# Edge encoding in file order, in the same steps as the row counts of a count matrix

**Profiler page.** How to read it: one execution, slowest core, us unless ns; L and a number is a source line. 1 busy time by engine, 2 the same in 40 slices (tenths; PEclk the granted TensorE clock), 3 DMA queues, 4 the chain that set the end, 5 groups by cost and what they waited for, 6 DMA issues and landing times. The chain is left out here.

```text
span 4084.0 us, 95883 instructions
## 1 busy us (share of the span) xinstructions
PE 3248.2 (80%) x24496; PEld 2884.2 (71%) x24496; DVE 2530.2 (62%) x7050; ACT 1697.4 (42%) x3622; POOL 1378.8 (34%) x1417
## 2 busy tenths in 40 slices
PE   1617688978883799999479999947999995299788
PEld 0405467855661599999359999944999994299566
DVE  4754444367785666666566666656666666697543
ACT  1414444044441355555225555522555552266000
POOL 0000000022221367667136766722677672000000
PEclk9555589989996899999789999978999997599889
DMA  0002266556661477777147777724777772221334
GB/s 26 1 4 104 95 218 214 169 174 221 222 229 49 145 214 215 214 213 215 48 132 215 214 214 213 215 65 121 214 214 214 214 214 69 71 87 55 134 131 155
DMA packets 380060, 627.88 MB, mean 154 GB/s; under 512 B 58352, under 2 KB 220635, under 8 KB 379863
## 3 DMA queue, kind: packets, MB, share of 16 engines
q1 hardware_dynamic: 311508, 419.28, 33.6%
q0 software_dynamic: 61280, 167.27, 13.2%
q10 hardware_dynamic: 7200, 40.50, 2.4%
HBM read 514.92 MB, written 111.93 MB: 153 GB/s over the span
## 5 line engine op out<-in xcount | busy, mean ns | idle before, releaser
L1394 POOL DMA_INDIRECT l_msg_got<-send_rows,l_msg_idx x1272 | 1219.4, 959 | 796.6 <-issue 523.3
L1489 PE MATMUL l_msg_ps<-l_w,l_msg_hid_t 128*128 128x128 f32 x4992 | 658.3, 274 | 0.0
L1529 ACT ACTIVATE l_msg_hid_t<-l_msg_ps 128x512 f32<-128x512 f32 x627 | 375.0, 598 | 646.0 <-PE l_msg_ps L1480 646.0
L1489 PEld LDWEIGHTS l_msg_ps<-l_w,l_msg_hid_t 128*128 128x128 f32 x4992 | 611.0, 191 | 0.0
L1474 PE MATMUL l_msg_ps<-l_msg_edge,l_we_h 128*128 128x256 f32 x2508 | 603.1, 303 | 0.0
L1422 DVE TENSOR_TENSOR l_msg_msg_b<-l_msg_ps,l_b 128x256 f32<-128x256 f32 x624 | 264.9, 424 | 331.8 <-PE l_msg_ps L1489 328.3
L1170 PE MATMUL l_spread_ps<-l_spread_parts,l_spread_at 125*125 125x384 bf16 x2500 | 433.0, 332 | 28.3 <-DMA l_spread_at<-a_cols 22.2
L1435 DVE TENSOR_TENSOR l_agg<-l_agg,l_msg_ps_a 125x256 f32 x627 | 263.9, 421 | 286.8 <-issue 286.8
L1474 PEld LDWEIGHTS l_msg_ps<-l_msg_edge,l_we_h 128*128 128x128 f32 x2508 | 429.9, 190 | 0.0
L1521 ACT CAST l_msg_near<-l_recv_hl 125x512 fp32r x630 | 390.9, 620 | 93.8 <-issue 40.1
L1468 PE MATMUL l_msg_ps<-ident,l_msg_got 128*128 128x128 f32 x2508 | 379.7, 274 | 48.0 <-DMA l_msg_got<-send_rows,l_msg_idx 48.0
(11 more groups left out here) (311 smaller groups left out, 5043.2 us busy)
## 6 DMA issues: line engine op xcount, KB each, us to landing
l_msg_edge<-edges SPq DMA_DIRECT2D x636, 256.0 KB
l_spread_at<-a_cols SPq DMA_DIRECT2D x75, 800.0 KB, 4.3
edges<-encode_both SPq DMA_DIRECT2D x114, 512.0 KB, 2.9
l_msg_rel_b<-rel_rows SPq DMA_DIRECT2D x636, 64.0 KB
encode_raw<-in_edge_attr SPq DMA_DIRECT2D x228, 128.0 KB, 2.2
l_msg_got<-send_rows,l_msg_idx POOLq DMA_INDIRECT x1272
a_cols<-l_spread_at ACTq DMA_DIRECT2D x25, 800.0 KB, 8.5
a_rows<-count_a_sb ACTq DMA_DIRECT2D x25, 782.0 KB, 3.3
```

Of the source, the lines that this page charges most:

```text
L1394: pool.indirect_dma_start(got[m][:, h, :], None, p_dram, bass.IndirectOffsetOnAxis(ap=idx[m][:, h:h + 1], axis=0)).then_inc(gathered[m], 16)
L1489: ins = nc.tensor.matmul(ps2[q][:, h, 0:D], hid_t[q][:, c, h * 128:(h + 1) * 128], M.w2[:, c, :], start=(c == 0), stop=(c == 1))
L1529: nc.scalar.activation(hid_t[q][:, :, :], ps1[q][:, :, :], ACT.Relu).then_inc(relu1, 1)
```

**Starting point.**

| what | value |
|---|---|
| time before, median of 3 runs | 4078.97 us (4077.5 to 4083.47) |
| profiled execution: time, span | 4085.75 us, 4084.0 us |
| TensorE matmul busy | 3248.2 us (80%) |
| VectorE busy | 2530.2 us (62%) |
| ScalarE busy | 1697.4 us (42%) |
| GpSimd busy | 1378.8 us (34%) |
| mean granted TensorE clock | 0.884 |

**Reference program.**

```python
edge_index = jnp.stack([src, dst])
h = relu(layernorm(x)); x = x + L0(h, edge_index)          # GCN, two convolutions
h = relu(layernorm(x)); x = x + L1(h, edge_attr, src, dst) # message passing
h = relu(layernorm(x)); x = x + L2(h, edge_index)          # hypergraph attention
h = relu(layernorm(x)); x = x + L3(h, edge_index)          # GCN, two convolutions

# L1:
e = layer_norm(gelu(edges @ w_edge + b_edge), scale, offset)
for l in range(3):
    m = relu(concat([n[senders], n[receivers], e]) @ msg_w1[l] + msg_b1[l])
    m = relu(m @ msg_w2[l] + msg_b2[l])
    agg = segment_sum(m, receivers)
    n = n + layer_norm(concat([n, agg]) @ upd_w[l] + upd_b[l])
```

**Modification.**

`encode_and_count` replaces `encode_edges` and does most of what `count_edges` did. It runs 100 steps, four for each window. A step encodes 500 edges in file order (four tiles of 125) and counts 6, 6, 6 or 8 of the sender classes of its window (25, and a column of padding). Its one-hot tiles are [128, 128, 8]. Encoded edges are stored as [128, 2, 50000] in file order, and the message loops read 256 edges from the group's first edge on, with an address loaded into a register. `count_edges` becomes `recount_edges`, which redoes all 25 windows when more than one pass is needed and one window (`again` = 1) otherwise. The stage runs ahead of L0.

```diff
+            nc.vector.tensor_scalar(K.again[:, :], passes_i[:, :], float(W - 1), 1.0, ALU.mult, ALU.add).then_inc(passed, 1)
...
-def count_edges(nc, ctx, K, cells, a_dram):
+def recount_edges(nc, ctx, K, cells, a_dram):
...
-            with sp.Fori(0, W) as w:
+            with sp.Fori(0, again(sp)) as w:
...
-def encode_edges(nc, ctx, K, attr, attr_by_window, w_edge, b_edge, edges):
+def encode_and_count(nc, ctx, K, attr, attr_by_window, w_edge, b_edge, edges, cells, a_dram):
     B = 4
-    CHUNKS = TILES // B
+    FIRST, COUNT = (0, 6, 12, 18), (6, 6, 6, 8)
...
-                    for k in range(B // 2):
-                        first = sp.value_load(K.first_of[0:1, bass.ds((c * (B // 2) + k).value, 1)], min_val=0, max_val=E - G)
-                        sp.dma_start(raw[m][:, 2 * k:2 * k + 2, :],
-                                     table[bass.ds(first, G), :].rearrange("(t l) d -> l t d", l=128)).then_inc(raw_in[m], 16)
+                    sp.dma_start(raw[m][:, :, :], table[bass.ds((c * ROWS).value, ROWS), :].rearrange("(k l) d -> l k d", l=TILE)).then_inc(raw_in[m], 16)
...
+            def store_counts(c, m, n):
+                at_least(sp, taken, c + 1)
+                width = min(COUNT[m] * R, NP - FIRST[m] * R)
+                sp.dma_start(a_dram[bass.ds(n.value, 1), :, FIRST[m] * R:FIRST[m] * R + width].rearrange("a p n -> p (a n)"),
+                             a_sb[m][:, 0:width]).then_inc(a_out[m], 16)
...
+            def count(c, m, n):
+                b = m % 2
+                at_least(pe, hot, c * 2 + 2)
+                at_least(pe, taken, c)
+                per = COUNT[m] // 2
+                for k in range(COUNT[m]):
+                    ins = nc.tensor.matmul(ps_c[:, k // per, (k % per) * R:(k % per + 1) * R], oh_r[b][:, :, k], oh_s[b][:, 0:R, k],
+                                           start=(k % per == 0), stop=(k % per == per - 1), skip_group_check=True)
+                ins.then_inc(counted, 1)
...
-            pipeline(pe, CHUNKS, [(1, transpose_in), (0, linear), (-2, transpose_back)])
+            pipeline(pe, STEPS, [(1, transpose_in), (0, count), (0, linear), (-3, transpose_back)])
...
-            pipeline(act, CHUNKS, [(1, copy_in), (0, gelu), (-3, copy_high)])
+            pipeline(act, STEPS, [(1, copy_in), (0, take_counts), (0, gelu), (-4, copy_high)])
...
+                    spot = cell[:, bass.ds(n.value, 1), at_k:at_k + COUNT[m]].to_broadcast([128, rows, COUNT[m]])
+                    nc.vector.tensor_tensor(oh[b][:, 0:rows, 0:COUNT[m]], K.number[:, 0:rows, 0:COUNT[m]], spot, ALU.is_equal).then_inc(hot, 1)
...
-            pipeline(dve, CHUNKS, [(0, take_stats), (-3, take_low), (0, take_moments), (-1, normalise(0)), (0, take_variance),
-                                   (-1, normalise(1))])
+            pipeline(dve, STEPS, [(1, one_hots(0)), (0, take_stats), (1, one_hots(1)), (0, take_moments), (-1, normalise(0)),
+                                  (0, take_variance), (-1, normalise(1)), (-4, take_low)])
...
-                sp.dma_start(edge[m][:, :, :, :].rearrange("p t c l -> p (t c l)").bitcast(F32),
-                             edges[:, bass.ds((g * 2).value, 2), :, :].rearrange("p t c l -> p (t c l)")).then_inc(e_in[m], 16)
+                sp.sem_inc(asked, 1)
+                begin = sp.value_load(K.first_of[0:1, bass.ds(g.value, 1)], min_val=0, max_val=E - G)
+                sp.dma_start(edge[m][:, :, :].bitcast(F32), edges[:, :, bass.ds(begin, G)]).then_inc(e_in[m], 16)
...
-    edges = nc.dram_tensor("edges", (D, TILES, 2, 128), F32, kind="Internal").ap()
+    edges = nc.dram_tensor("edges", (D, 2, E), F32, kind="Internal").ap()
...
-            count_edges(nc, ctx, K, cells, a_dram)
+            encode_and_count(nc, ctx, K, io["edge_attr_128"], by_window[2], io["L1_gnn_w_edge"], io["L1_gnn_b_edge"], edges, cells, a_dram)
+            recount_edges(nc, ctx, K, cells, a_dram)
```

More of the change, by code:

```diff
@@ L198, in __init__ @@
         self.win_of = sb("win_of", [128, 1 + GROUPS], I32)
-        self.deg, self.dinv = sb("deg", [128, W, 3]), sb("dinv", [R, W])
+        self.deg, self.dinv = sb("deg", [128, W, 4]), sb("dinv", [R, W])
         self.x, self.mean, self.rstd = sb("x", [R, W, D]), sb("mean", [R, W]), sb("rstd", [R, W])
         self.iota_i, self.number = sb("iota_i", [128, G], I32, sorting), sb("number", [128, 128, SPAN], BF16, sorting)
-        self.passes = sb("passes", [1, 1], I32, sorting)
+        self.passes, self.again = sb("passes", [1, 1], I32, sorting), sb("again", [1, 1], I32, sorting)
         self.below16, self.lift = sb("below16", [128, 128], BF16, sorting), sb("lift", [57, CLASSES, 128], BF16, sorting)
@@ L476 @@
 MAX_PASSES = -(-E // 128)
+STEPS = 4 * W
+ROWS = E // STEPS
+TILE = ROWS // 4
+assert TILE * 4 * STEPS == E and TILE <= 128
 assert SPAN * SLABS == TILES and SPAN % 2 == 0
@@ L576, in _ @@
             link(nc.vector.tensor_scalar(passes_i[:, :], passes_i[:, :], 7, None, ALU.logical_shift_right))
-            nc.vector.tensor_scalar(K.passes[:, :], passes_i[:, :], 1, None, ALU.max).then_inc(passed, 1)
+            link(nc.vector.tensor_scalar(K.passes[:, :], passes_i[:, :], 1, None, ALU.max))
+            link(nc.vector.tensor_scalar(passes_i[:, :], K.passes[:, :], 2.0, 1.0, ALU.min, ALU.subtract))
+            nc.vector.tensor_scalar(K.again[:, :], passes_i[:, :], float(W - 1), 1.0, ALU.mult, ALU.add).then_inc(passed, 1)
             for k, number in enumerate((row, rel)):
@@ L662, in _ @@
             sp.sem_inc(saved, 1)
-def count_edges(nc, ctx, K, cells, a_dram):
-    BANKS = ((0, 2), (2, 2), (4, 3))
+def recount_edges(nc, ctx, K, cells, a_dram):
+    BANKS = ((0, 2), (2, 2), (4, 2), (6, 1))
     PER = CHUNK // R
[L670 to L673, removed]
+    with Part(nc, "recount", ctx) as p:
+        cell = p.sb("cell", [128, CELL], BF16)
+        oh_s, oh_r = p.sb("oh_s", [128, R, CLASSES + 1], BF16), p.sb("oh_r", [128, 128, CLASSES + 1], BF16)
+        a_sb = p.sb("a_sb", [128, 7 * CHUNK], BF16)
         zeros = p.sb("zeros", [128, CHUNK], BF16)
         ps = p.ps("ps", [128, 7, 512])
[L676 to L680, removed]
+        cell_in, cell_used, asked, hot, cleared, counted, taken, stored = (
+            p.sem(n) for n in ("cell_in", "cell_used", "asked", "hot", "cleared", "counted", "taken", "stored"))
         block = p.block()
@@ L684, in passes, with again @@
             return eng.value_load(K.passes[0:1, 0:1], min_val=1, max_val=MAX_PASSES)
+        def again(eng):
+            return eng.value_load(K.again[0:1, 0:1], min_val=1, max_val=W)
         @block.sync
@@ L693, in _ @@
                     sp.sem_inc(asked, 1)
[L694 to L697, removed]
+                    sp.dma_start(cell[:, :], cells[bass.ds(q, 1), :, bass.ds(w * CELL, CELL)].rearrange("a p n -> p (a n)")).then_inc(cell_in, 16)
         @block.vector
@@ L701, in _ @@
             nc.vector.memset(zeros[:, :], 0.0).then_inc(cleared, 1)
-            dve.sem_inc(cell_used, 4)
+            dve.sem_inc(cell_used, 1)
             n = passes(dve)
-            with dve.Fori(0, n * W) as i:
-                dve.wait_ge(cell_ready, i + 1)
-                dve.wait_ge(counted[-1], i + 1)
+            with dve.Fori(0, again(dve) * n) as i:
+                dve.wait_ge(cell_in, i * 16 + 16)
+                dve.wait_ge(counted, i + 1)
                 for k, (oh, rows) in enumerate(((oh_s, R), (oh_r, 128))):
-                    spot = cell[:, bass.ds(i & 3, 1), k * (CLASSES + 1):(k + 1) * (CLASSES + 1)].to_broadcast([128, rows, CLASSES + 1])
-                    nc.vector.tensor_tensor(at(oh, i & 1).rearrange("p (r c) -> p r c", c=CLASSES + 1),
-                                            K.number[:, 0:rows, 0:CLASSES + 1], spot, ALU.is_equal).then_inc(hot, 1)
+                    spot = cell[:, k * (CLASSES + 1):(k + 1) * (CLASSES + 1)].unsqueeze(1).to_broadcast([128, rows, CLASSES + 1])
+                    nc.vector.tensor_tensor(oh[:, :, :], K.number[:, 0:rows, 0:CLASSES + 1], spot, ALU.is_equal).then_inc(hot, 1)
                 dve.wait_ge(hot, i * 2 + 2)
@@ L718, in _ @@
                 nc.tensor.matmul(ps[:, bank, 0:CHUNK], zeros[:, 0:128], zeros[:, :], start=True, stop=True, skip_group_check=True)
-            pe.sem_inc(counted[-1], 2)
+            pe.sem_inc(counted, 1)
             n = passes(pe)
[L721 to L725, removed]
+            with pe.Fori(0, again(pe)) as w:
+                pe.wait_ge(taken, w * len(BANKS) + 1)
+                for bank in range(7):
+                    nc.tensor.matmul(ps[:, bank, 0:1], zeros[:, 0:128], zeros[:, 0:1], start=True, stop=False, skip_group_check=True)
                 with pe.Fori(0, n) as q:
@@ L728, in _ @@
                     pe.wait_ge(hot, i * 2 + 2)
[L729 to L735, removed]
+                    for c in range(CLASSES):
+                        at_c = (c % PER) * R
+                        ins = nc.tensor.matmul(ps[:, c // PER, at_c:at_c + R], oh_r[:, :, c], oh_s[:, :, c],
```

(120 more changed lines are left out.)

**Effect.** Run time went up by 2.1%.

The kernel takes 4166.26 us (median of 4 runs, 4161.31 to 4167.72) where the kernel before took 4080.91 us beside it (median of 4): a ratio of 1.0208, 95% interval 1.019 to 1.0225. It is slower by some 85 us. The profiled execution has a span of 4165.9 us and a mean granted clock of 0.842.

What follows compares the result with a forecast made beforehand. The prediction added engine work per step (VectorE about 3.9 us, TensorE 3.75) and took 4.25 us with waits. Counting and encoding fall from 620 to about 465 us, less 15 us given back in messages: 3,939 us, range 3,880 to 4,015.

Steps and rivals of the forecast that it cites:

- With the waits that remain I take 4.25 us a step: New encode-and-count stage: each of 100 steps takes 4.25 us including remaining waits, 425 us plus 15 us of ramps.
- TensorE 3.75 us: New stage: TensorE's work per step, 3.05 us plus 6.25 count matmuls, 3.75 us in all.
- VectorE 3.9 us: New stage: VectorE's work per step, 2.9 us a chunk plus about 1.0 us of one-hots, about 3.9 us.
- The full clock was assumed for the new stage: New stage: count matmuls were sized at the full clock of the earlier encoding stage.
- 0.1 to 0.12 us at the full clock: New stage: time of one count matmul, taken from about 0.19 us at clock 0.5 (14.7 us for 76).
- The one-hots at 1.0 us a step: New stage, VectorE: four narrower pairs of one-hots should come to about 1.0 us a step.
- The recount at 25 us: Separate recount, run once for one window: start, 26 matmuls, four evictions and one exposed store, 25 us.
- The 15 us for the message loops: Message loops: allowance of 15 us for 1 KB unaligned edge pieces and register loads, most expected to hide.
- The way to the other side that was named: Doubled pieces slow message gathers, half-rate one-hots make steps 5.3 us: 4,165 us; slower by over 0.2% had chance 0.08.

**Why the prediction was wrong.**

The forecast was 3,939 us with a range of 3,880 to 4,015, and the kernel took 4,166.

The main cause of the outcome is a ring of waits, closed by the place of one VectorE instruction, with count matmuls in it that cost more than twice what was forecast. The one-hot tile of the receivers for the next step stands behind the statistics of the present one (for its normalisation), which wait for its GELU, which waits for its linear map; the next step's count matmuls wait for that one-hot, and the next linear map stands behind them on TensorE. So steps that were meant to overlap follow each other in a ring, and most of them ran at TensorE's half clock. With that tile written ahead of the statistics and nothing else changed, the kernel took 3958.4 us instead of 4166.3, inside the forecast range and faster than the kernel before.

It takes both, the ring and the dear count matmuls. The matmuls became cheap when they read adjacent columns of the same one-hot tiles, in a kernel whose counts are then not those of the edges. Times in us:

| | receiver one-hot behind the statistics | receiver one-hot ahead of them |
|---|---|---|
| operand columns 16 bytes apart | 4166.3 | 3958.4 |
| adjacent operand columns | 3978.5 | 3947.9 |

Either mend alone brings the time into the forecast range, 208 and 188 us lower; both together bring 218.

Point by point:

- "With the waits that remain I take 4.25 us a step" is the step that failed: it added up what each engine has to do (TensorE 3.75 us, VectorE 3.9 us), and took the rest as small. A step took 6.68 us. The order in which VectorE takes its work, written out in the diff, was not followed from linear map to one-hot to count. At the full clock the ring takes 5.41 us for a step that counts six classes, and 4.10 us without the ring; at the half clock it takes 6.80 us, and 6.14 without it.
- The full clock was assumed for the new stage because encoding alone had it. The granted clock was 0.57: of 99 steps, 65 ran at the half clock (1.2 GHz) and 10 at the full one, and without the ring 5 and 74. So of the 208 us, some 65 to 130 are the wait itself (0.7 to 1.3 us in each of 100 steps), and the rest came back through the clock. A part can be had without opening the ring: with four matmuls of 512 columns added to TensorE's wait in every step, the clock was 0.88 and the kernel took 4094.4 us, 72 us less with more work.
- Count matmuls at "0.1 to 0.12 us at the full clock" were mis-sized, in two ways. The row behind them, 14.80 us for 76 matmuls (the forecast writes 14.7), holds 14 matmuls of a single column beside the 62 that count; the counting ones took 0.23 us each there, not 0.19 (530 in 122.0 us). And the halving that was taken for granted did not come: six take 1.55 us in the new stage, 0.26 us each, the same in a step at the lower clock and in one at the full clock. Their operands are columns 16 bytes apart. With adjacent columns they took 62.6 us of TensorE instead of 166.8 over the stage.
- Without the ring, the steps at the full clock take 4.29 us on average, close to the forecast's 4.25. This is luck in part: TensorE, put at 3.75 us, is busy 4.20 us of them, because of the count matmuls.
- The one-hots at 1.0 us a step held nearly: two of 0.54 us each, of 0.67 in every fourth step.
- The recount at 25 us held: from 988 us, when the last encoding work ends, to 1013 us, when the degrees begin.
- The 15 us for the message loops did not come. The edge reads bring the queue to 72,348 packets instead of 50,136 in 480 us, the DMA share goes from 0.72 to 0.79, and the loops keep 214 GB/s and 144 transposes of gathered rows in 100 us; the three of them took 2,022 us, and 2,025 before.
- The way to the other side that was named, messages slowed by doubled pieces and one-hots at half rate, gave nearly the measured time (4,165 us), and neither half of it happened. That agreement is luck.

On the strided operands, the Trainium skill's page "Advanced Engine Details and Errata", section "SBUF Cachelines", says that the on-chip memory serves 16-byte lines and that a read that goes to a new line for every element pays for it. The runs agree: 0.26 us for a count matmul with 16-byte steps, and six in 0.52 us, 0.09 us each, with adjacent columns at the full clock.

On the clock, the Trainium skill's page "TensorE: Matmul & The Clock Gate", section "A second HAM failure mode: psum-queue depth-cycling", tells of a kernel in which short idles between groups of matmuls made the clock swing between its two levels. The trace agrees in part: with the ring there are idles of 0.4 to 1.3 us once a step, and a clock that changes from one step to the next. But with the ring opened, TensorE was busy 19.99 of the 20 us from 340 to 360 us at a clock of 1.00, and ran at 0.50 from 362 to 374 us, after an idle of 0.16 us.

**What to carry to other kernels.**

When two stages are woven into one loop, follow each engine's order of work for a whole turn and look for a ring: an instruction that needs nothing, standing behind one that waits for this turn's result, ties the next turn to it. Adding up busy times finds the fullest engine and misses this. Size a matmul by rows with the same operand steps, and by its own rows, not by a tile's mean over unlike ones. Take a stage's clock from a run of that stage, not of its parts. And try two suspects apart and together: here each looked like nearly the whole loss when mended alone.

**What the runs showed of the hardware.**

- The busy share of TensorE does not tell its clock. Over the same 400 us of the stage it was busy 92% at a clock of 0.57 (ring), 99% at 0.88 (ring opened), 96% at 0.88 (work added in the wait), 82% at 0.79 (adjacent columns) and 83% at 0.85 (ring opened and adjacent columns). What exactly held the clock down stays open: each of the edits raised it, and none brought it to 1.0.
- Adding 400 matmuls, four of 512 columns in each step's wait, made the kernel 72 us faster (4094.4 against 4166.3 us).
- A count matmul (128 x 128 by 128 x 125, bf16) with operands in 16-byte steps takes 0.26 us at either clock level (six in 1.55 us); with adjacent columns it takes 0.09 us at the full clock.
- Edge reads in twice as many pieces and at unaligned starts, 256 KB a group, cost 7 points of DMA share (0.72 to 0.79) and no time.
